# A decoder layer's graph stream: turns and aggregations one step later, six exponential buffers, each weight's low half split two steps after its high half

## What was changed

Turning and copying of a unit go from step k-2 to k-3, aggregation from k-4 to k-5, and what hangs on them (self and neighbour terms, features, exponential units, residual and normalisation) goes one step later; the stream has 73 steps instead of 72. The ring of exponential buffers has six places instead of four. The high halves of w1 stand at other steps, and every low half is two steps after its high half. The space comes from putting the turned x2 into the key stacks' tile and two small routing tiles into the work area.

```diff
-STEPS = UNITS + 8
+STEPS = UNITS + 9
+RING = 6
...
-W1_STEP = {13: 0, 14: 1, 16: 2, 18: 3, 20: 4, 22: 5, 29: 6, 30: 7}
+W1_STEP = {11: 0, 13: 1, 15: 2, 17: 3, 19: 4, 21: 5, 27: 6, 29: 7}
 W2_STEP = {42: 0, 45: 1, 48: 2, 51: 3, 54: 4, 57: 5}
-X2_STEP = {41: 0, 49: 1, 64: 2}
+LOW_AFTER = 2
+X2_STEP = {41: 0, 49: 1, 65: 2}
...
-        es = carve([P, 4, 2, S])
+        es = carve([P, RING, 2, S])
...
             # ScalarE
-                    if 0 <= k - 2 < UNITS:
-                        pt_copy(k - 2)
+                    if 0 <= k - 3 < UNITS:
+                        pt_copy(k - 3)
...
             # VectorE
-                wait(dve, pt_full, n - 3)
+                wait(dve, pt_full, n - RING + 1)
...
-                    if k in W1_STEP:
-                        low_w1(W1_STEP[k])
-                    if k in W2_STEP:
-                        low_w2(W2_STEP[k])
+                    if k - LOW_AFTER in W1_STEP:
+                        low_w1(W1_STEP[k - LOW_AFTER])
+                    if k - LOW_AFTER in W2_STEP:
+                        low_w2(W2_STEP[k - LOW_AFTER])
...
             # TensorE
-                    if 0 <= k - 2 < UNITS:
-                        turn_p(k - 2)
+                    if 0 <= k - 3 < UNITS:
+                        turn_p(k - 3)
...
-                    if k % 2 == 0 and 0 <= k - 4 < UNITS:
-                        agg((k - 4) // 2)
+                    if k % 2 == 1 and 0 <= k - 5 < UNITS:
+                        agg((k - 5) // 2)
```

More of the change, by code:

```diff
@@ L77, in bank_uses @@
         uses += [("mt", b) for b in at_step(MT_STEP, k)]
-        if 0 <= k - 2 < UNITS:
-            uses.append(("p", k - 2))
+        if 0 <= k - 3 < UNITS:
+            uses.append(("p", k - 3))
         nxt = k // 8 + 1
-        if k % 8 == 4:
+        if k % 8 == 5:
             if nxt < len(LAYERS):
@@ L85, in bank_uses @@
                 uses.append(("z", nxt - 2))
-        if k % 8 == 5 and nxt < len(LAYERS):
+        if k % 8 == 6 and nxt < len(LAYERS):
             uses += [("feat", nxt), ("nT", nxt)]
@@ L109, in decoder_layer @@
         w2 = sb("w2", [P, E, 8, D])
-        work = sb("work", [P, 10240])
+        work = sb("work", [P, 10752])
         def carver(area):
@@ L174, in decoder_layer @@
         w1g = carve([P, 2, D])
-        x2T = carve([P, 2, S])
         carve = carver(work[:, :])
@@ L229, in decoder_layer @@
         nT = sb("nT", [P, 2, S], BF16)
-        mx = sb("mx", [P, 4, 2])
-        psums = sb("psums", [P, 4, 2])
+        mx = sb("mx", [P, RING, 2])
+        psums = sb("psums", [P, RING, 2])
         grv = sb("grv", [P, 2, 2])
         mone = sb("mone", [P, 2])
+        x2T = KS[:, 0, :, :, :].rearrange("p a g n -> p (a g n)").bitcast(F32)[:, 0:2 * S].rearrange("p (a n) -> p a n", a=2)
         W1now = [KS[:, :, :, :, :].rearrange("p b a g n -> p (b a g n)").bitcast(F16), work[:, 6144:8192].bitcast(F16)]
@@ L258, in decoder_layer @@
         slot = sb("slot", [P, T, 2], I32)
-        big = sb("big", [P, TILES, E])
-        big2 = sb("big2", [P, TILES, E])
+        big, big2 = (work[:, TILES * E * i:TILES * E * (i + 1)].rearrange("p (a e) -> p a e", a=TILES) for i in range(2))
         tiles_e = sb("tiles_e", [P, E])
@@ L615, in inverse_sums @@
                 wait(pool, pt_full, n - 1)
-                nc.gpsimd.tensor_tensor(grv[:, n % 2, :], psums[:, n % 4, :], mone[:, :], ALU.pow).then_inc(recip_ready, 1)
+                nc.gpsimd.tensor_tensor(grv[:, n % 2, :], psums[:, n % RING, :], mone[:, :], ALU.pow).then_inc(recip_ready, 1)
                 pool.wait_ge(recip_ready, n + 1)
@@ L624, in _ @@
                     inverse_root(norm_x1(b), 2, 0)
-                if n in (29, 37, 61):
-                    inverse_root(norm_x2((29, 37, 61).index(n)), 2, 2)
+                if n in (30, 38, 62):
+                    inverse_root(norm_x2((30, 38, 62).index(n)), 2, 2)
                 if n == 8:
@@ L734, in gexp @@
                 for i in range(2):
-                    ins = nc.scalar.activation(es[:, n % 4, i, :], es[:, n % 4, i, :], ACT.Exp, scale=-1.0,
-                                               bias=mx[:, n % 4, i:i + 1],
-                                               accum_out=psums[:, n % 4, i:i + 1])
+                    ins = nc.scalar.activation(es[:, n % RING, i, :], es[:, n % RING, i, :], ACT.Exp, scale=-1.0,
+                                               bias=mx[:, n % RING, i:i + 1],
+                                               accum_out=psums[:, n % RING, i:i + 1])
                 ins.then_inc(p_ready, 1)
@@ L770, in steps @@
                         gexp(k - 1)
-                    if k % 2 == 1 and k + 1 < UNITS:
+                    if r in (1, 3, 5) and k + 1 < UNITS:
                         fifth((k + 1) // 2)
-                    if r == 0 and li >= 1:
+                    if r == 1 and li >= 1:
                         elu_exp(li - 1, 0)
-                    if r == 4 and li >= 1:
+                    if r == 5 and li >= 1:
                         elu_exp(li - 1, 1)
@@ L784, in steps @@
                         copy_maxima(b)
-                    if r == 5 and li + 1 < len(LAYERS):
+                    if r == 6 and li + 1 < len(LAYERS):
                         copy_feat(li + 1)
+                    if r == 7 and li + 1 < len(LAYERS):
+                        fifth((k + 1) // 2)
                     if k in W1_STEP:
@@ L792, in steps @@
                         copy_x2(X2_STEP[k - 1])
-                    if k - 4 in X2_STEP and k < UNITS or k == 66:
+                    if k - 4 in X2_STEP and k < UNITS or k == 67:
                         route_exp(X2_STEP[k - 4] if k < UNITS else 2)
@@ L1010, in mask_max @@
                 dve.wait_ge(nb_fifth, n // 2 + 1)
-                wait(dve, pt_full, n - 3)
+                wait(dve, pt_full, n - RING + 1)
                 for i in range(2):
                     ins = nc.vector.scalar_tensor_tensor(
-                        out=es[:, n % 4, i, :], in0=ps[:, EB[n // 2 % 2], S * i:S * i + S],
+                        out=es[:, n % RING, i, :], in0=ps[:, EB[n // 2 % 2], S * i:S * i + S],
                         scalar=sself[:, li % 2, it, 2 * hp + i:2 * hp + i + 1], in1=nfifth[:, n // 2 % 2, i, :],
@@ L1020, in mask_max @@
                     ins = nc.vector.tensor_tensor_reduce(
-                        out=es[:, n % 4, i, :], in0=es[:, n % 4, i, :], in1=Mt[:, b % 2, it, :], scale=1.0,
-                        scalar=3.0e38, op0=ALU.add, op1=ALU.min, accum_out=mx[:, n % 4, i:i + 1])
+                        out=es[:, n % RING, i, :], in0=es[:, n % RING, i, :], in1=Mt[:, b % 2, it, :], scale=1.0,
+                        scalar=3.0e38, op0=ALU.add, op1=ALU.min, accum_out=mx[:, n % RING, i:i + 1])
                 ins.then_inc(masked, 1)
@@ L1050, in steps @@
                         mask_max(k)
-                    if li >= 1 and r in (0, 4):
+                    if li >= 1 and r in (1, 5):
                         elu_out(li - 1, r // 4)
-                    if r == 5 and li + 1 < len(LAYERS):
+                    if r == 6 and li + 1 < len(LAYERS):
                         sn_parts(li + 1)
-                    if r == 6 and li + 1 < len(LAYERS):
+                    if r == 7 and li + 1 < len(LAYERS):
                         n_turned(li + 1)
[L1057 to L1067, removed]
+                    if 1 <= li <= len(LAYERS) and r in (0, 4):
+                        elu_in(li - 1, r // 4)
+                    if r == 6 and li >= 1 and LAYERS[li - 1][1] == 1:
+                        graph_out(LAYERS[li - 1][0])
+                    if r == 0 and li >= 2 and LAYERS[li - 2][1] == 1:
+                        if k == STEPS - 1:
+                            route_slots(2)
+                        graph_norm(LAYERS[li - 2][0])
                     for b, g, u in at_step(S_STEP, k):
@@ L1088, in steps @@
                             route_slots(X2_STEP[k - 7])
-                    if k == 64:
+                    if k == 66:
                         route_logits(2)
-                    if k == 65:
+                    if k == 67:
                         route_choose(2)
@@ L1452, in turn_p @@
                         c0 = 256 * i + 128 * jt
-                        ins = nc.tensor.matmul(ps[:, pb_bank("p", n), c0:c0 + 128], es[:, n % 4, i, 128 * jt:128 * jt + 128],
+                        ins = nc.tensor.matmul(ps[:, pb_bank("p", n), c0:c0 + 128], es[:, n % RING, i, 128 * jt:128 * jt + 128],
                                                diag[:, n % 2, i, :], start=True, stop=True)
@@ L1498, in steps @@
                         units(b, g, [u])
-                    if k % 2 == 0 and 0 <= k - 4 < UNITS:
-                        agg((k - 4) // 2)
-                    if r == 4:
+                    if k % 2 == 1 and 0 <= k - 5 < UNITS:
+                        agg((k - 5) // 2)
+                    if r == 5:
                         if nxt < len(LAYERS):
@@ L1505, in steps @@
                             turn_z(nxt - 2)
```

(10 more changed lines are left out.)

## The program it belongs to

```python
def gat_layer(x, adj, W, a_self, a_neigh, b):
    feat = jnp.einsum('nf,hfo->hno', x, W)
    attn_self = jnp.einsum('hno,ho->hn', feat, a_self)
    attn_neigh = jnp.einsum('hno,ho->hn', feat, a_neigh)
    e = attn_self[:, :, None] + attn_neigh[:, None, :]
    e = jax.nn.leaky_relu(e, LRELU_ALPHA)
    e = e + MASK_VAL * (1.0 - adj)[None, :, :]
    alpha = jax.nn.softmax(e, axis=-1)
    out = jnp.einsum('hnm,hmo->hno', alpha, feat) + b[:, None, :]
    ...
    return jax.nn.elu(out)
...
x = _layernorm(x + _L0_attn_ref(x, Wq, Wk, Wv, Wo))
x = _layernorm(x + _L0_xattn_ref(ctx_512, x, ...))      # adj = x, two gat layers
x = _layernorm(x + _L0_ffn_ref(x, gate_w, gate_b, w1, b1, w2, b2))
```

## The kernel as it stood

| what | value |
|---|---|
| time, median of 3 (lowest to highest) | 672.27 us (670.96 to 673.33) |
| the profiled execution's own time / its span | 673.88 us / 672.1 us |
| TensorE matmul busy | 481.1 us, 72% of the span |
| VectorE busy | 412.1 us, 61% |
| ScalarE busy | 303.0 us, 45% |
| GpSimd busy | 222.6 us, 33% |
| mean granted TensorE clock | 0.841 |
| load of a weight, 1 MB, issue to landing, median | 7.0 us |
| chain that ended last, by engine | PE 44%, DVE 22%, issue 8%, POOL 8%, ACT 8%, DMA 6% |

### Its profile

How to read it: one execution, slowest core, us unless ns; L and a number is a source line. 1 busy time by engine, 2 the same in 40 slices (tenths; PEclk the granted TensorE clock), 3 DMA queues, 4 the chain that set the end, 5 groups by cost and what they waited for, 6 DMA issues and landing times.

```text
span 672.1 us, 13025 instructions
## 1 busy us (share of the span) xinstructions
PE 481.1 (72%) x4254; PEld 327.2 (49%) x4274; DVE 412.1 (61%) x1116; ACT 303.0 (45%) x752; POOL 222.6 (33%) x324
## 2 busy tenths in 40 slices
PE   6655876797676787767987857667305999999930
PEld 3422433365454454444555635445205788888820
DVE  4949356347946747777357587673572656565517
ACT  1402430574337844237654655554123666666610
POOL 6000000242525624335336467476220122222212
PEclk9967997899777987786998776868556999999985
DMA  8321100521003311000004700000255666666424
GB/s 239 81 77 51 31 1 1 148 74 45 17 2 126 126 64 63 1 0 3 2 2 137 239 1 25 8 17 16 73 181 197 233 239 226 243 228 243 167 68 144
DMA packets 34683, 64.55 MB, mean 96 GB/s; under 512 B 4788, under 2 KB 27140, under 8 KB 31300
## 3 DMA queue, kind: packets, MB, share of 16 engines
q1 hardware_dynamic: 31384, 57.70, 26.3%
q0 software_dynamic: 1872, 5.13, 2.2%
q10 hardware_dynamic: 1380, 1.12, 0.5%
HBM read 30.49 MB, written 9.20 MB: 59 GB/s over the span
## 4 chain that ended last, share of the span: by engine, by line
PE 44%; DVE 22%; issue 8%; POOL 8%; ACT 8%; DMA 6%; SPq 2%; another core or an unknown queue 1%; ACTq 1%; POOLq 0%; DVEq 0%
PE ps L1604 9%; PE ps L1379 6%; PE ps L1453 6%; DVE w L926 6%; PE ps L1617 5%; POOL work L619 3%; DVE work L1013 3%; PE ps L1619 2%; POOL grv L616 2%; PE ps L1423 2%; ACT w L719 2%; POOL x_rows L608 2%; DVE w L940 2%; ACT w L763 2%; DVE work L1020 2%
## 5 line engine op out<-in xcount | busy, mean ns | idle before, releaser
L1453 PE MATMUL ps<-work 128*128 128x128 f32 x512 | 89.3, 330 | 29.5 <-POOL work L619 25.1
L616 POOL TENSOR_TENSOR grv<-psums,mone 128x2 f32<-128x2 f32 x64 | 60.2, 940 | 149.5 <-ACT work L735 149.3
L1453 PEld LDWEIGHTS ps<-work 128*128 128x128 f32 x512 | 80.4, 236 | 39.3 <-POOL work L619 31.7
L619 POOL TENSOR_SCALAR work<-ident,grv 128x128 f32<-128x128 f32 x128 | 91.4, 725 | 6.3
L926 DVE TENSOR_REDUCE w<-ps 128x2 f32<-128x512 f32 (+1 forms) x96 | 63.0, 686 | 36.2 <-PE ps L1313 29.2
L735 ACT ACTIVATE work<-work,mx 128x256 f32<-128x256 f32 x128 | 63.6, 501 | 32.9 <-DVE mx L1020 32.9
L719 ACT ACTIVATE w<-ps 128x512 f32<-128x512 f32 x96 | 53.6, 595 | 49.6 <-remote 13.7
L844 ACT ACTIVATE work<-ps,b1T 128x128 f32<-128x128 f32 x184 | 52.1, 365 | 44.6 <-PE ps L1604 44.6
L743 ACT ACTIVATE work<-ps 128x512 f32<-128x512 f32 x64 | 38.0, 595 | 60.8 <-PE ps L1453 60.6
L1013 DVE SCALAR_TENSOR_TENSOR work<-ps,sself,work 128x256 f32<-128x256 f32 x128 | 55.6, 475 | 14.3 <-ACT work L729 13.8
L1617 PE MATMUL ps<-w,work 128*128 x184 | 61.1, 379 | 2.2 <-DVE work L1215 2.2
(11 more groups left out here) (195 smaller groups left out, 892.8 us busy)
## 6 DMA issues: line engine op xcount, KB each, us to landing
w<-in_w SPq DMA_DIRECT2D x14, 1024.0 KB, 7.0
KS<-w SPq DMA_DIRECT2D x12, 1024.0 KB
work<-w SPq DMA_DIRECT2D x11, 1024.0 KB, 4.5
work<-x_rows SPq DMA_DIRECT2D x23, 129.0 KB, 2.1
work<-in_w SPq DMA_DIRECT2D x2, 1024.0 KB, 8.1
w<-y_rows SPq DMA_DIRECT2D x8, 256.0 KB, 4.5
q_parts<-w SPq DMA_DIRECT2D x8, 192.0 KB, 2.8
w<-q_parts SPq DMA_DIRECT2D x8, 192.0 KB
```

The lines of the kernel that those rows point to most:

```text
L616: nc.gpsimd.tensor_tensor(grv[:, n % 2, :], psums[:, n % 4, :], mone[:, :], ALU.pow).then_inc(recip_ready, 1)
L619: ins = nc.gpsimd.tensor_scalar(diag[:, n % 2, i, :], ident[:, :], grv[:, n % 2, i:i + 1], None, ALU.mult)
L1453: ins = nc.tensor.matmul(ps[:, pb_bank("p", n), c0:c0 + 128], es[:, n % 4, i, 128 * jt:128 * jt + 128], diag[:, n % 2, i, :], start=True, ...
```

## Expected

No engine is full; in-order work and the split's loop between ScalarE and VectorE set the pace. Gains of 12 us (w2), 9 us (w1) and 3 us (diagonals), less 2 us drain, make 22 us less: 651 us, range 638 to 668.

## On the chip

Change in run time: -6.3%.

With the change the kernel takes 631.58 us (median; 626.04 to 636.06) against 672.13 us before: a ratio of 0.9369 with a 95% interval of 0.9306 to 0.9432, or 40.5 us less. The forecast was 651 us. The profiled execution is the slowest of those after (636.06 us), and the ratio leaves it out, so its stretches are read for their pattern and to about 1%.

What follows compares the result with a forecast made beforehand.

Steps and rivals of the forecast that it cites:

- its two terms: Splits of w1 and w2 in the graph stream: 9 us gained for all eight of w1, 12 us for six of w2.
- the wait for the high half sets a pace: Graph stream's splits: VectorE waits 36.5 + 21.7 us for ScalarE's high halves, then makes the low half before masking the next unit.
- the later turn is worth 3 us: Graph stream outside the splits: turning a step later gives GpSimd a step more; fewer waits for diagonals give 3 us.
- the fullest engine reaches about 85%: Split stretches: fullest engine reaches about 85%, so the w2 stretch and first w1 stretch each go from 45 to 39 us.
- The stretch from 300 to 360 us: Graph stream, taken as without splits: TensorE busy 51.19 of 60 us, the source of the 85%.
- the first w1 stretch: Graph stream's first stretch with w1 splits: counted as three splits, going from 45 to 39 us.
- the longer drain costs 2 us: Graph stream's drain: it gets longer with the change and costs 2 us.
- six buffers are needed so that masking is not held: Exponential buffers in the graph stream: six go with the later turn so masking is not held; no separate size given.
- the reloads of the raw w1 buffers could hold ScalarE: w1 splits: ScalarE stands 4 us for each of six reloads, 24 us lost, about 683 us; chance of slower 0.08.

## Review

### Why the forecast held in direction and missed in size

The forecast was 651 us, faster by 21 us (its terms add up to 22 us), in a range that ended at 638 us; the kernel became faster by 40.5 us, to 631.6 us. The cause of the outcome is that two serial loops ran through the same steps, and the change opened both. One is the split: VectorE waits for ScalarE's high half in the step in which it was made, and masks the next unit after the low half. The other is the turn: exponentials on ScalarE, reciprocals and diagonals on GpSimd, turn on TensorE, copy on ScalarE, aggregation and all that hangs on it. Opening the split alone (every low half two steps behind its high half) took the kernel from 672.2 to 654.6 us, opening the turn alone to 664.8 us, both to 631.6 us. Where most of w1 is split, units 13 to 23, either loop held most of the time by itself: opening the first alone gained 5.7 us, the second alone nothing, both 18.7 us. Where w2 is split, units 40 to 62, the gains only added up: 7.3 and 7.7 us alone, 15.2 us together.

The 18.5 us beyond the forecast's 22 come out so: the split alone gave 3.4 us less than its two terms, the later turn alone 6.4 us more than its 3 us less 2 us of drain, and 15.5 us came only from both together.

- *That the wait for the high half sets a pace* was right, and nearly in size: with the change, VectorE's 58 us of waiting for high halves shrank to 1.4 us, and the split alone gave 17.6 us, where 9 us for w1 and 12 us for w2 had made it 21. That they come so near is in part luck: with the split alone w1's stretch, units 13 to 39, gave 13.4 us and w2's, units 40 to 62, 7.3 us.
- *That the later turn is worth 3 us*, added to the rest as if the parts were independent, is the step that failed. Alone it gave 7.4 us, and once the split was open 23.0 us (654.6 to 631.6). The forecast went by TensorE's wait for diagonals, 25.1 us, as a small sum beside the splits. That wait is no measure of it. It was 18.5 us in units 40 to 62, where the later turn gave 7.7 us, and 1.1 us in units 16 to 23, where most of the joint gain came up. There, with the split alone open, VectorE stood 20.1 us for aggregations and what follows them, where it had stood 21.1 us for high halves: the wait had only changed its name, and the stretch stayed at 53.0 us (53.6 before). With both open it took 41.6 us.
- *That the fullest engine reaches about 85%* was too low where w1 is split. TensorE came to 92% there (50.2 of 54.7 us). And the forecast held its busy time for fixed, while it fell from 55.6 to 50.2 us for the same units as the granted clock rose from 0.86 to 0.97. With both parts, units 13 to 39, in which all eight splits of w1 stand, gave 26.0 us (18.7 + 7.3), and units 40 to 62 gave 15.2 us. Two readings behind the terms were off besides. The stretch from 300 to 360 us, taken as one without splits for the 85%, holds two of w1's; behind them TensorE is busy 43.44 of 48 us. And the first w1 stretch, 195 to 240 us, holds four low halves and not three (from 201.44, 205.53, 218.25 and 228.32 us).
- *That the longer drain costs 2 us*: from unit 63 to the end 4.4 us were given back, and 2.5 us in the changed kernel with four buffers; how much of that is the drain itself no run shows.
- *That six buffers are needed so that masking is not held* was right in the wait and wrong in its worth. With four buffers VectorE waited 10.8 us for turns before masking, and the changed kernel took 628.5 us, the same.
- *That the reloads of the raw w1 buffers could hold ScalarE*, the rival, did not happen: in the changed kernel no wait of ScalarE for a load of w1 stands among the stream's waits. Nor was the second step of distance needed: with the low half one step behind its high half the kernel took 630.6 us.

The two low halves that the 85% overlooked, in the kernel before, and the window behind them:

```profile
305.96 2.29 DVE L909 SCALAR_TENSOR_TENSOR w<-w 128x2048 f16<-128x2048 f32 x1 [6.61 <-ACT w L755]
...
310.02 2.27 DVE L909 SCALAR_TENSOR_TENSOR w<-w 128x2048 f16<-128x2048 f32 x1
```

```profile
312.00:360.00 48.00, 43.44 (x448) 28.07 (x452) 27.82 (x87) 29.80 (x77) 20.45 (x32) 0.93 0.01 2
```

Why the turn's step matters was tried from two sides. Where w2 is split, units 40 to 62, the matter is GpSimd's way to the turn: with the split alone they took 89.9 us, with GpSimd's reciprocals left out as well 82.5 us, and 82.0 us with the whole change; with the turn alone of that put back to its early step they took 90.3 us. Where w1 is split it isn't that: leaving the reciprocals out gained nothing in units 16 to 23, while copying and aggregating a step later, with the turn kept early, brought 53.0 to 47.8 us, and the later turn the rest to 41.6 us. How much of that rest is the clock (0.96 against 1.00, busy 40.4 against 37.8 us) and how much the order on TensorE is open; no run held the clock and changed the order. Which link of the turn's loop held units 16 to 23 is open too.

### What to carry to other kernels

When engines take fixed lists in order, look for every loop that crosses them in one step, not only for the one with the largest wait: opening one can show the next, as in units 16 to 23, where VectorE's 21.1 us of one wait became 20.1 us of others. A part that gives little alone may be half of a change, so try the parts singly and together, and compare them stretch by stretch: in one the gains may add up, in another neither part gains without the other. And where TensorE stands often and short, count a lower busy time, not only less idle time, as part of what a removed wait can give.

### What the runs showed of the hardware

The clock. Over units 16 to 23 the granted clock was 0.91 before, with TensorE busy 43.15 of 53.55 us, and 1.00 after, with 37.84 of 41.63 us. In the kernel before, three turns of eight matmuls each at the start of this stretch show both levels (timeline; start, us, engine, line). The first stands behind idle times on TensorE of 3.79 us (up to 205.66) and 1.20 us, the last behind dense work from 210.12 us on:

```profile
208.25 2.08 PE L1453 MATMUL ps<-work 128*128 128x128 f32 x8 [1.20 <-POOL work L619]
...
212.49 1.32 PE L1453 MATMUL ps<-work 128*128 128x128 f32 x8
...
217.58 1.05 PE L1453 MATMUL ps<-work 128*128 128x128 f32 x8
```

2.08 us is the first turn, at the lower level (1.2 GHz), 1.05 us the same at the higher one (2.4 GHz). The Trainium skill, page "TensorE: Matmul & The Clock Gate", section "What's actually happening", says that the throttled state is the default and activity releases it; these rows agree.

A collision that the change moved. In 12 of the 14 low halves of the kernel before, a reciprocal of GpSimd starts beside VectorE's low half and ends about 0.6 us after it. It takes 1.36 to 1.84 us so, where the one at 212.87 us, with no low half beside it, takes 0.72 us:

```profile
201.44 2.29 DVE L909 SCALAR_TENSOR_TENSOR w<-w 128x2048 f16<-128x2048 f32 x1 [8.80 <-ACT w L755]
202.47 1.84 POOL L616 TENSOR_TENSOR grv<-psums,mone 128x2 f32<-128x2 f32 x1 [11.48 <-ACT work L735]
```

With the change it is a diagonal in 7 of the 14 and a reciprocal in 4; here a diagonal in one of w1's splits (L912 is its low half):

```profile
205.75 1.41 POOL L620 TENSOR_SCALAR work<-ident,grv 128x128 f32<-128x128 f32 x2
...
208.93 2.28 DVE L912 SCALAR_TENSOR_TENSOR w<-w 128x2048 f16<-128x2048 f32 x1
209.21 2.48 POOL L620 TENSOR_SCALAR work<-ident,grv 128x128 f32<-128x128 f32 x1
```

Two diagonals took 1.41 us beforehand; one took 2.48 us, and ended 0.48 us after the low half did. The collision lies in the turn's loop, before the diagonals are ready; what it costs the kernel no run shows. The Trainium skill, page "SBUF — State Buffer", section "SBUF: two separate sides", says that a VectorE operation with two inputs from SBUF and a GpSimd operation that reads SBUF exclude each other for a whole instruction; the low half has two such inputs, and the rows agree. Over the whole run the diagonals' busy time rose from 91.4 to 97.0 us, and that of the reciprocals fell from 60.2 to 52.1 us.
